# A routed attention block: the last output tile in pieces of 384 and 128 columns instead of 256 and 256

### Which function is being tuned?

```python
xn = layernorm(x)                                   # x: (8, 1024, 512) fp32
q, k, v = (xn @ W.T for W in (Wq, Wk, Wv))          # W: (512, 512)
s = softmax(q @ k.T / sqrt(512)) @ v                # per sequence of 1024
r = (relu(xn @ W1 + b1) @ W2 + b2) * sigmoid(tanh(xn @ Wg1 + bg1) @ Wg2 + bg2)
e = argmax(softmax(r))                              # one of 16 experts
g = silu(xn * expert_scales[e] + expert_biases[e])
out = x + s * g
```

### What was edited?

The two pieces of the last tile get new bounds, columns 0 to 383 and 384 to 511. The same bounds go to the matmuls, to the DVE work and to the stores. The number of matmuls, of DVE instructions and of stores stays as it was.

```diff
     HALF_D = D // 2
+    LAST = (slice(0, D - P), slice(D - P, D))
     LEFT, RIGHT = slice(0, HALF_D), slice(HALF_D, D)
...
             for half in range(2):
-                cols = slice(half * HALF_D, (half + 1) * HALF_D)
+                cols = LAST[half]
                 sp.wait_ge(out_built, NT + half)
                 sp.dma_start(out_tiles[:, NT - 1, cols], xres[:, NT - 1, cols]).then_inc(stored, 16)
...
                 for half in range(2):
-                    finish(i, i + half, slice(half * HALF_D, (half + 1) * HALF_D))
+                    finish(i, i + half, LAST[half])
...
             for half in range(2):
-                attend(NT - 1, NT - 1 + half, slice(half * HALF_D, (half + 1) * HALF_D))
+                attend(NT - 1, NT - 1 + half, LAST[half])
```

### Where does the old version spend its time?

One profiled execution on the slowest core, in us unless ns is written; L12 is line 12 of the kernel. 1 busy time (PEld: TensorE's weight loads), 2 busy tenths in 40 slices (PEclk: granted clock), 3 DMA queues, 4 the chain that ended last, 5 costly groups with the idle time before them and its releaser, 6 DMA issues.

```text
span 187.4 us, 2173 instructions; the slowest of 8 cores (186.1 to 187.4 us)
## 1 busy us (share of the span) xinstructions
PE 179.1 (96%) x828; PEld 147.1 (79%) x828; DVE 118.2 (63%) x218; ACT 68.8 (37%) x116; POOL 51.7 (28%) x43
## 2 busy tenths in 40 slices
PE   6697899999999999999999999999999999999993
PEld 6474587888888888888887888888888888888892
DVE  2468798267221456527876888999542999951251
ACT  4335654334153321223433766754220595000000
POOL 1275743093000000261420356510000199300000
PEclk9999999999999999999999999999999999999999
DMA  6898910000000000049991000391000101021111
GB/s 171 210 322 263 322 66 0 0 0 0 3 0 2 0 0 0 3 186 181 218 250 60 3 0 0 70 321 56 5 0 0 56 0 58 3 112 56 56 56 56
DMA packets 7466, 14.84 MB, mean 79 GB/s; under 512 B 1440, under 2 KB 1952, under 8 KB 7328
## 3 DMA queue, kind: packets, MB, share of 16 engines
q1 hardware_dynamic: 6160, 10.25, 17.4%
q0 software_dynamic: 1152, 4.19, 9.0%
q10 hardware_dynamic: 144, 0.26, 0.4%
HBM read 12.61 MB, written 2.10 MB: 78 GB/s over the span
## 4 chain that ended last, share of the span: by engine, by line
PE 86%; DVE 5%; DMA 4%; SPq 1%; POOL 1%; issue 0%
PE ps L719 58%; PE ps L830 23%; DMA xn<-x 4%; PE ps L790 2%; DVE xn L481 2%; DVE st L470 1%; DVE xnT_lo L459 1%; POOL rstd L303 1%; PE ps L731 1%; PE ps L805 1%; SPq L240 1%; PE ps L798 0%; PE ps L812 0%; SPq L239 0%; DVE xn L612 0%
## 5 line engine op out<-in xcount | busy, mean ns | idle before, releaser
L830 PE MATMUL ps<-V_hi,PT_hi 128*128 128x512 f32 (+1 forms) x72 | 26.6, 370 | 0.0
L830 PE MATMUL ps<-V_hi,PT_lo 128*128 128x512 f32 (+1 forms) x72 | 26.4, 366 | 0.0
L830 PE MATMUL ps<-V_lo,PT_hi 128*128 128x512 f32 (+1 forms) x72 | 26.3, 366 | 0.0
L719 PE MATMUL ps<-yT_hi,xnT_hi 128*128 128x512 f32 x64 | 25.0, 391 | 0.0
L719 PE MATMUL ps<-yT_hi,xnT_lo 128*128 128x512 f32 x64 | 24.9, 389 | 0.0
L719 PE MATMUL ps<-yT_lo,xnT_hi 128*128 128x512 f32 x64 | 24.9, 389 | 0.0
L343 POOL TENSOR_TENSOR total<-total,st_keys 128x512 f32<-128x512 f32 x12 | 18.4, 1533 | 8.5 <-ACT st_keys L406 7.6
L330 POOL DMA_INDIRECT rows<-expert_table,expert x8 | 8.6, 1080 | 43.4 <-DVE expert L555 34.6
L391 ACT ACTIVATE st_keys<-ps 128x512 f32<-128x512 f32 x16 | 9.6, 600 | 26.3 <-PE ps L719 26.3
L459 DVE TENSOR_TENSOR PT_lo<-st_keys,PT_hi 128x512 fp32r<-128x512 f32 x16 | 18.7, 1184 | 0.0
L612 DVE SCALAR_TENSOR_TENSOR xn<-ps,rden,xn 128x512 f32<-128x512 f32 (+1 forms) x9 | 6.2, 688 | 14.6 <-PE ps L830 14.6
(11 more groups left out here) (105 smaller groups left out, 354.2 us busy)
## 6 DMA issues: line engine op xcount, KB each, us to landing
xres<-x SPq DMA_DIRECT2D x1, 2048.0 KB, 11.2
out<-xres SPq DMA_DIRECT2D x7, 256.0 KB, 2.0
xn<-x SPq DMA_DIRECT2D x4, 256.0 KB, 8.3
w1g_raw<-W1g SPq DMA_DIRECT2D x4, 256.0 KB, 8.6
xn<-x SPq DMA_DIRECT2D x1, 1024.0 KB, 11.4
wv_raw<-WvT SPq DMA_DIRECT2D x1, 1024.0 KB, 11.2
wq_raw<-Wq SPq DMA_DIRECT2D x3, 256.0 KB, 6.6
wk_raw<-Wk SPq DMA_DIRECT2D x3, 256.0 KB, 6.8
```

The source lines that it names most:

```text
L719: mm = pe.matmul(dst, stat(a, k), mov(m, k), start=(k == 0 and s == 0), stop=(k == KC - 1 and s == 2))
L830: mm = pe.matmul(dst, PT[n][a][:, c, first:first + P], V[m][:, c, cols], start=(c == 0 and s == 0), stop=(c == NT - 1 and s == 2))
```

### How fast was the old version?

| what | value |
| --- | --- |
| time before, median of 3 (lowest, highest) | 189.49 us (189.27, 213.62) |
| profiled execution, its own time | 189.23 us |
| its span on the slowest core (8 cores: 186.1 to 187.4) | 187.4 us |
| TensorE busy in the span | 179.1 us, 96% |
| chain that ended last | PE 86%, DVE 5%, DMA 4% |
| granted TensorE clock | 1.000 of full speed |

### Did it help?

Slower: a run takes 0.58% more time than it did.

| what | before | 384 and 128 columns |
| --- | --- | --- |
| time, median of 13 runs each | 189.46 us | 190.79 us |
| ratio, 95% interval | 1 | 1.0058, 1.0033 to 1.0083 |
| profiled execution: time, span of its slowest core | 189.23, 187.4 us | 190.79, 189.0 us |
| last 512-column matmul's start to the last matmul's start | 5.86 us on all 8 cores | 6.93 us on all 8 cores |

The ratio is +0.58%, 1.1 us, with an interval from 0.6 to 1.6 us (0.0033 and 0.0083 of 189.46 us). The ratio leaves out the one execution before that fell in the chip's slower state (213.62 us), and it is not the quotient of the medians, which lie 1.33 us apart. The kernel is slower by a little, well within 2%.

What follows compares the result with a forecast made beforehand. TensorE was taken to set the end, through the last tile's 48 matmuls and what follows them. Matmuls +1.0 us, DVE pair -0.26 and store -0.1 gave about +0.6 us: 190.1 us, range 188.9 to 192.2.

Steps and rivals of the forecast that it cites:

- The matmuls, the main cause: Last tile's 48 matmuls: 4.2 us for the first piece plus 2.57 us for the second, 6.77 us, 1.0 us more.
- The 384-column half of the sum: First piece of the last tile: 24 matmuls of 384 columns at 0.175 us each, 4.2 us.
- The evidence for the pace: Four 128-column transposes in a row take 0.60 us; if one lasts 0.28 us, they start 0.107 us apart.
- The tail: Two DVE instructions behind the last matmul, on 128 columns instead of 256: 0.13 us off each, 0.26 us together.
- The store: Last store, half as large, may land 0.1 us earlier; an estimate without a row.
- The sum: Whole kernel: 1.0 - 0.26 - 0.1, about +0.6 us net.
- Both rivals that were named: Last tile's short matmuls: 0.065 us pace, weight loads hidden, 189.1 us; or 0.23 us like full ones, 4.0 us more, 193 us.

### Why was the prediction right?

- **What bounds the kernel there.** It was said that TensorE sets the end, and that only the matmuls of the last tile and what follows the last of them count. The chain after shows the same: matmuls without a gap, two DVE instructions, the store. The DVE is idle for 1.3 us before the last piece, so nothing but the matmuls holds that piece up.
- **The matmuls, the main cause.** The forecast was 1.0 us more, because a 128-column matmul would start 0.107 us after the one before it and not the 0.065 us of its columns. Measured: 0.111 us apart, and from the last full-width matmul's start to the last matmul's start 6.93 us against 5.86 us before, 1.07 us more on all 8 cores. The 384-column half of the sum came out as forecast, 4.19 us for 4.2.
- **Why the pace is 0.111 us.** The reason given, that each matmul brings a weight load of its own, was a conjecture until it was tried. It holds, and it is the main cause of the slower time. With only half the weight columns behind the short matmuls (they then compute 64 of the 128 tokens) they start 0.060 us apart, that stretch falls to 5.79 us, and the kernel takes 0.9974 (0.9942 to 1.0007) of the time before instead of 1.0058. With 128 weight columns the pace is 0.112 us for 64, 0.111 us for 128 and 0.112 us for 192 moving columns: a floor, and not a price on top of the columns. Half the weight columns also mean half the output rows, which that run does not separate; but with 128 output rows the first short matmul, whose weights could load behind a long one, lasts 0.22 us like those of the halved run, and the next ones 0.27 or 0.28 (durations with modelled ends). The Trainium skill, "TensorE: Matmul & The Clock Gate", section "LDWEIGHTS (loading the stationary operand)", puts a weight load at its columns divided by 1.2, in ns, an estimate of 107 ns for 128 and 53 ns for 64 columns; the pace of 0.111 us agrees with the first within 4 ns, and the 0.060 us is only an upper bound for the second, since 128 moving columns may set it by themselves. Its section "Back-to-back issue gap" gives about 81 ns for each matmul in a stream with 128 moving columns; this fp32r product measured 111 ns, and the measurement decides.
- **The evidence for the pace was weaker than its result.** It was taken from four transposes, 0.107 us apart if one lasts 0.28 us; by their measured 272 ns it is 0.109 us. Their weight loads last 0.14 us each, and those of this product 0.19 us:

```profile
L812 PEld LDWEIGHTS ps<-ident,total x8: 138/140/143, 130.0 to 164.6; 128*128 128x128 f32 x8
L812 PE MATMUL ps<-ident,total x8: 270/272/275, 130.2 to 164.7; 128*128 128x128 f32 x8
```

  (The three numbers are the shortest, the median and the longest duration in ns.) So the agreement in pace was not owed to like instructions, and that it came within 4 ns was in part luck; without the run with half the weights it would have proved little.
- **The tail.** The forecast took 0.26 us away from the DVE pair. From the last matmul's start to the end of the DVE work it is now 0.99 us (185.95 to 186.94) and was 1.26 us (184.03 to 185.29): 0.27 us less, and the same within 0.01 us on all eight cores. With the two pieces swapped, the short one first, the same stretch is 1.59 us and the ratio to before 1.0105 (1.0061 to 1.0149), so this credit is real.
- **The store.** 0.1 us was taken off for it without a row, and that came out right in size, by luck. From the end of the DVE work to the end of the span it is 2.09 us after and 2.21 us before, averaged over eight cores, 0.12 us less; on the slowest core alone 2.06 and 2.11. The cores of one execution differ by more than this (2.11 to 2.35 us before, 1.95 to 2.28 after), but other widths fit: 1.97 us with a last piece of 64 columns, 2.30 us with one of 384.
- **The sum.** 1.07 - 0.27 - 0.12 is +0.68 us by the terms measured, +0.6 us was forecast, and the executions show +1.1 us with an interval of 0.6 to 1.6 us. The rest is scatter of the slowest core, as far as the runs show. What comes ahead of the last tile differs from core to core: the last 512-column matmul starts between 176.78 and 178.17 us on the eight cores before and between 176.32 and 179.02 us after, while from the first attention matmul to it pass 39.29 or 39.30 us on every core of both. Averaged over all eight cores and all runs counted, the span is 187.62 us with the change (13 runs) and 186.91 us without it (25 runs), 0.71 us more, which is what the terms give. These 25 runs were taken later; medians of the two batches of the kernel before are 189.46 and 189.74 us. In the profile after, the slowest core is also the only one of the eight that lost time on TensorE from 80 to 100 us; its row there (window, length, PE busy, granted clock, DMA share, GB/s):

```profile
80.00:100.00 20.00, 19.08 (x87) 1.00 0.82 208
```

  It lacks 0.92 us of TensorE, and the other seven, and all eight before, are full (20.00). Its chain of waits holds the gather of the expert rows with 6% of the span, which the chain before does not name; that this gather caused the gap is not shown. Nothing of that code was touched.
- **Both rivals that were named fell.** That the short matmuls keep to the pace of their columns (189.1 us) fails on the 0.111 us; only with the weights halved did the kernel take about that, 189.23 us. That a 128-column matmul costs 0.23 us like a full one (193 us) fails on the same number.

### What carries over to other kernels?

A stream of matmuls that each load their own weights has a least distance that goes with the width of those weights: 0.111 us at 128 weight columns, and 0.060 us or less at 64. Here a matmul of 64 or 128 moving columns costs as much as one of 192, and one of 256 only 0.01 us more. So cut a last piece small enough to shorten the work behind it, but not below the width where the weight load shows. The trade is a sum: 24 matmuls times what the floor adds (24 x 0.046 us, 1.1 us at 128 columns), against what the smaller last piece saves behind the last matmul (for 128 columns less, 0.27 us of two DVE instructions and 0.12 us of the store). None of the other cuts that were run was faster than two halves; widths between 192 and 256 were not tried.

### What was not expected of the hardware?

The floor is flat: 64, 128 and 192 moving columns start 0.112, 0.111 and 0.112 us apart with 128 weight columns, while 256 columns are at 0.12 us. Above it only the columns count: from 256 to 384 columns the pace grows from 0.120 to 0.174 us, 0.054 us for 128 columns, at a granted clock of 1.00, the level of 2.4 GHz. With 64 weight columns the pace at 128 moving columns was 0.060 us, only 0.006 us above that price of the columns alone and a little below the 0.065 us that the line through 256 and 512 columns gives.

A weight load's duration in the profile (0.19 us) is not the distance that it enforces (0.111 us). In the run with half the weights, loads that last 0.14 us start 0.06 us apart, so they overlap, and the pace has to be read from the starts. A short matmul's duration, too, is longer by 0.05 us or more when it comes straight behind another short one (0.27 us against 0.22 at 128 columns, 0.28 against 0.19 at 64), though it moves the same columns.
